# Chunks of 128 edges, fetched once and shared by neighbouring node tiles, in a graph network kernel

## The chip, the cores and the metric

One core of one Trainium2 chip runs the whole program in one launch. The metric is the device time in microseconds, here the median of three runs.

## The reference

Four graph layers, each with a residual and a layernorm, over 12500 nodes of 64 features (98 tiles of 128 nodes) and 212500 edges sorted by destination (100000 pairs in both directions and 12500 loops). Cut to what matters:

```python
# layer 0, twice: relational convolution, one matrix per edge type, mean over (type, dst)
msg  = x[src];  sums = segment_sum(msg, edge_type * N + dst);  mean = sums / max(cnt, 1)
agg  = einsum('rnc,rcd->nd', mean, W) + x @ root + bias
# layer 1: messages from an MLP of (x[src], x[dst], edge features), summed over dst, GRU
h    = relu(concat(x[src], x[dst], edge_attr) @ W1.T + b1);  agg = segment_sum(h @ W2.T + b2, dst)
# layer 2, three times: agg = segment_sum(x[src] * edge_weight, dst); MLP(agg + x)
# layer 3: sheaf diffusion; two 4x4 orthogonal maps per edge from an MLP of both ends, applied
#          to x[src], summed over dst
```

In layers 0 and 2 an edge's contribution is a row of a table in DRAM (`relation_table`, with one row per node and type, or `node_table`) times a weight per edge, summed over the edges of one destination. Those are the "plain gather passes": rel1, rel2, gin1, gin2, gin3. gin1 also counts how often each node is a source.

## The kernel before

**Steps.** `constants_and_plan` counts on the device where each node tile's edges begin. A step is up to 128 consecutive edges of one node tile: its first edge is the tile's first edge plus a multiple of 128, and a tile begins with a new step. All loops run over 1760 steps (`STEPS`), in 55 bodies (`BODIES`) of 8 groups (`BODY`) of 4 steps (`GROUP`). Steps past the last edge gather only padding, whose source is one fixed row (`PAD_SRC`).

**Alignment.** `align_edges` fills arrays of [128 edges, steps]: the gather rows `src_i` and `row_i`, the place in the tile `drel`, the weights `ew` and `norm`, the type `typ`. For each of 14 groups of 128 steps POOL reads 128 consecutive elements per step with an indirect DMA, for five arrays (L475); TensorE transposes them (L517 to L519), VectorE copies them out of PSUM (L501 to L508), and SP stores `places` for the sheaf pass.

**A plain pass** (`gather_pass`). POOL issues an indirect DMA per step (L550) that gathers 128 rows of 64 floats into a ring of 16 slots (`RING` = 4 groups). VectorE builds for each step a 128x128 matrix that has the edge's weight at its place (L612), TensorE multiplies it with the gathered rows into one of four PSUM banks (L675), and VectorE adds the result to the columns of the step's tile in `acc` (L601), whose number it reads from `tile_row` into a register. Before a group TensorE waits for its matrices (`built`), for its PSUM bank to be added (`added`) and for its rows (`gather0` to `gather3`). POOL waits before a group until the group four before it is used (`used`), and once per 16 steps for indices, which ScalarE copies (`copy_indices`, L570). In gin1 VectorE also builds two bf16 matrices per step (L707, L708), and TensorE counts the sources with them (L682).

**The other passes.** `message_pass` gathers in the same way, loads edge features with SP at the step's first edge (`start_row`), and has more matmuls per step (L803 to L842), among them eight per group whose operand is addressed by a register (L823). `sheaf_pass` works in batches of 16 steps, with 160 gathers in POOL's loop body (L1515). The stages stand one behind the other, each in a block that all engines leave together: plan, `weigh_relations`, `align_edges`, `relation_nodes`, rel1, and so on.

Of the kernel before, what the change touches and what calls it, by code (L numbers as in the profile page):

```python
# [29 lines left out]
P = 128  # L30
# [27 lines left out]
STEPS_P = PLAN_GROUPS * P  # L58
EPS = 1e-5
# [56 lines left out]

def wait_apart(eng, mem, sem, value):

    eng.wait_ge(sem, value)
    eng.sem_inc(mem.sems["waited"].sem, 1)  # L120
# [7 lines left out]
def constants_and_plan(nc, mem, dram):  # L128

    ctx = ExitStack()  # L130
    with ctx:
# [16 lines left out]
        step_f = sb("plan_step_f", [P, PLAN_GROUPS])  # L148
# [11 lines left out]
        tile_f = sb("plan_tile_f", [P, PLAN_GROUPS])  # L160
        start_f = sb("plan_start_f", [P, PLAN_GROUPS])
        rows_i = sb("plan_rows_i", [PLAN_GROUPS, 2, P], I32)
# [13 lines left out]
        def _(sp):  # L176
# [5 lines left out]
            for a in range(2):  # L182
                sp.dma_start(dram["plan_rows"][a].rearrange("(g s) -> g s", s=P), rows_i[:, a, :]).then_inc(stored.sem, 16)
            sp.wait_ge(stored.sem, stored.at(32))
            sp.dma_start(mem.tile_row[0:1, :], dram["plan_rows"][0:1, :]).then_inc(stored.sem, 16)
            sp.dma_start(mem.start_row[0:1, :], dram["plan_rows"][1:2, :]).then_inc(stored.sem, 16)
            sp.wait_ge(stored.sem, stored.at(64))
# [32 lines left out]
        def _(dve):  # L220
# [45 lines left out]
            nc.vector.tensor_tensor(steps_f[:, :], first[:, 1:TILES + 1], first[:, 0:TILES], ALU.subtract).then_inc(*link.next())  # L266
            dve.wait_ge(*link.done())
            nc.vector.tensor_scalar(steps_f[:, :], steps_f[:, :], float(P - 1), None, ALU.add).then_inc(*link.next())
            dve.wait_ge(*link.done())
            nc.vector.tensor_copy(steps_i[:, :], steps_f[:, :]).then_inc(*link.next())  # L270
            dve.wait_ge(*link.done())
            nc.vector.tensor_scalar(steps_i[:, :], steps_i[:, :], 7, None, ALU.arith_shift_right).then_inc(*link.next())
            dve.wait_ge(*link.done())
            nc.vector.tensor_copy(steps_f[:, :], steps_i[:, :]).then_inc(*link.next())
            dve.wait_ge(*link.done())
# [5 lines left out]
            nc.vector.scalar_tensor_tensor(offset[:, :], step0[:, 0:TILES - 1], -float(P), first[:, 1:TILES],  # L281
                                           ALU.mult, ALU.add).then_inc(*link.next())
# [5 lines left out]
            for g in range(PLAN_GROUPS):  # L288
# [6 lines left out]
                                               accum_out=start_f[:, g:g + 1]).then_inc(*link.next())  # L295
                dve.wait_ge(*link.done())
            nc.vector.scalar_tensor_tensor(start_f[:, :], step_f[:, :], float(P), start_f[:, :], ALU.mult, ALU.add).then_inc(*link.next())
            dve.wait_ge(*link.done())
            nc.vector.tensor_scalar(start_f[:, :], start_f[:, :], float(E), None, ALU.min).then_inc(*link.next())
            dve.wait_ge(*link.done())  # L300
            nc.vector.tensor_copy(mem.start_i[:, :], start_f[:, :]).then_inc(*link.next())
            dve.wait_ge(*link.done())
            nc.vector.tensor_scalar(mem.node0[:, :], tile_f[:, :], float(P), None, ALU.mult).then_inc(*link.next())
# [3 lines left out]
            nc.vector.tensor_copy(rows_i[:, :, :], rows_ps[0:PLAN_GROUPS, 0:2 * P].rearrange("g (a s) -> g a s", a=2)).then_inc(*link.next())  # L307
# [4 lines left out]
    loaded.passed(32), iotas.passed(7), counted.passed(3), counts_ready.passed(5), stored.passed(64)  # L312
# [122 lines left out]
def align_edges(nc, mem, dram):  # L435

    ctx = ExitStack()
    with ctx:
        sb = lambda name, shape, dt=F32: ctx.enter_context(nc.sbuf_tensor(name, shape, dt))  # L440
        raw_i = sb("align_raw_i", [P, 2, 3, P], I32)
        raw_w = sb("align_raw_w", [P, 2, 2, P])
        raw_f = sb("align_raw_f", [P, 2, 3, P])
        places = sb("align_places", [P, 2, P], BF16)
        start_now = sb("align_start", [P, 2], I32)
        ps = [ctx.enter_context(nc.psum_tensor(f"align_ps{j}", [P, 512], F32)) for j in range(2)]
        norm_ps = [ctx.enter_context(nc.psum_tensor(f"align_norm_ps{j}", [P, 512], F32)) for j in range(2)]
        sem = mem.sems
        gathered = [sem["gather0"], sem["gather1"]]
        chain, starts, raw_ready, turned, evacuated = (sem["dve_chain"], sem["made"], sem["dve_done"],  # L450
                                                       sem["pe_done"], sem["act_done"])
        places_ready, stored = sem["dve_done2"], [sem["store"], sem["store2"]]
        arrays = [dram["dst"], dram["src"], dram["typ"]]
        block = ctx.enter_context(nc.Block())

        @block.sync
        def _(sp):
            for j in range(2):
                sp.sem_inc(stored[j].sem, 16)
            with sp.Fori(0, PLAN_GROUPS // 2) as i:  # L460
                for j in range(2):
                    sp.wait_ge(places_ready.sem, places_ready.at(j + 1) + 2 * i)
                    sp.dma_start(dram["places"][bass.ds((2 * i + j) * P, P), :], places[:, j, :]).then_inc(stored[j].sem, 16)
            for j in range(2):
                sp.wait_ge(stored[j].sem, stored[j].at(16 + 16 * (PLAN_GROUPS // 2)))

        @block.gpsimd
        def _(pool):
            with pool.Fori(0, PLAN_GROUPS // 2) as i:
                for j in range(2):  # L470
# [41 lines left out]
        def _(pe):  # L512
            with pe.Fori(0, PLAN_GROUPS // 2) as i:
                for j in range(2):
                    pe.wait_ge(raw_ready.sem, raw_ready.at(j + 1) + 2 * i)
                    for a in range(3):
                        nc.tensor.transpose(ps[j][:, a * P:(a + 1) * P], raw_f[:, j, a, :], mem.ident[:, :])  # L517
# [1640 lines left out]
```

## Time and profile before

| | us |
|---|---|
| median of 3 runs | 17614.03 (17612.32 to 17614.83) |
| the profiled execution, and its span | 17612.94, 17611.1 |
| alignment | 230 to 358 |
| rel1, rel2 | 468 to 2702, 2812 to 5048 |
| message pass | 5175 to 7416 |
| gin1, gin2, gin3 | 7844 to 10080, 10255 to 12491, 12667 to 14903 |
| sheaf pass | 15200 to about 17511 |
| busy: POOL, PE, DVE, ACT | 11791, 9370, 7707, 2426 |

The passes' limits are the first gather's start and the last operation on VectorE (for the sheaf pass the last group's clearing matmul on TensorE). In the rows, PE is TensorE (PEld its weight loads), DVE VectorE, ACT ScalarE, POOL GpSimd and SP SyncE; an f32 matmul is two instructions. "idle before, releaser" is the time for which the engine stood idle ahead of the operation and what it waited for; "issue" is idle time with no wait that the profile shows.

### The profile page before, as it was taken

To read this page: it belongs to the slowest core of one execution; us is meant where nothing else is said; L and a number is where in the kernel's file an instruction comes from. 1 tells how busy PE (TensorE), PEld (TensorE's weight loads), DVE (VectorE), ACT (ScalarE), POOL (GpSimd) and SP (SyncE) were. 2 spreads that over 40 slices of the span, in tenths; PEclk is the share of its full clock that TensorE was granted. 3 is DMA by queue.
4 is the path that set the end of the run, shared out by engine and by line. 5 is a ranking of instruction groups with operands and counts; after the bars stand their busy time and mean duration, and the time that the engine had idled before them with its cause. 6 is when DMAs were issued, how large, how long until landed. Compare 5 with 4: busy or idle time off the path is not lost. (4 is left out here: it accounts for less than half of the span.)

```text
span 17611.1 us, 224691 instructions
## 1 busy us (share of the span) xinstructions
PE 9370.4 (53%) x45163; PEld 8099.9 (46%) x45164; DVE 7707.4 (44%) x32010; ACT 2426.3 (14%) x5584; POOL 11791.3 (67%) x12407
## 2 busy tenths in 40 slices
PE   2433334333358888864444453333533334788886
PEld 1333333333347777744444333333333333577775
DVE  6333334333333333236666523333233332588888
ACT  0000000000012222220000000000100000366664
POOL 1777775777747777517777657777477775377774
PEclk9555556555558787655555555555555555555555
DMA  2111113111122222301111211111211112122223
GB/s 73 41 26 26 26 26 81 26 26 26 26 29 39 39 39 39 30 15 26 26 26 26 24 25 26 26 26 26 22 26 26 26 26 21 45 67 66 66 66 46
DMA packets 614835, 614.52 MB, mean 35 GB/s; under 512 B 314031, under 2 KB 374612, under 8 KB 614518
## 3 DMA queue, kind: packets, MB, share of 16 engines
q0 software_dynamic: 396752, 438.90, 15.5%
q1 hardware_dynamic: 217766, 171.81, 3.4%
q8 instruction: 148, 2.42, 0.1%
q14 instruction: 169, 1.38, 0.0%
HBM read 531.95 MB, written 77.83 MB: 35 GB/s over the span
## 5 line engine op out<-in xcount | busy, mean ns | idle before, releaser
L550 POOL DMA_INDIRECT gin_rows<-node_table,gin_index_now x5280 | 5017.9, 950 | 2461.8 <-issue 1603.2
L675 PE MATMUL gin_ps<-gin_rows,gin_onehot 128*128 128x64 f32 x10560 | 2594.4, 427 | 3966.6 <-DMA gin_rows<-node_table,gin_index_now 3966.6
L675 PEld LDWEIGHTS gin_ps<-gin_rows,gin_onehot 128*128 128x128 f32 x10560 | 2350.9, 328 | 4227.2 <-DMA gin_rows<-node_table,gin_index_now 3690.7
L550 POOL DMA_INDIRECT rel_rows<-relation_table,rel_index_now x3520 | 3343.8, 950 | 1329.5 <-issue 1067.8
L675 PE MATMUL rel_ps<-rel_rows,rel_onehot 128*128 128x64 f32 x7040 | 1726.2, 427 | 2757.1 <-DMA rel_rows<-relation_table,rel_index_now 2757.1
L675 PEld LDWEIGHTS rel_ps<-rel_rows,rel_onehot 128*128 128x128 f32 x7040 | 1567.0, 328 | 2916.3 <-DMA rel_rows<-relation_table,rel_index_now 2183.5
L601 DVE TENSOR_TENSOR acc<-acc,gin_ps 128x64 f32 x5280 | 1148.0, 217 | 3843.1 <-PE gin_ps L675 3842.8
L550 POOL DMA_INDIRECT msgp_rows<-message_table,msgp_index_now x1764 | 1666.8, 945 | 706.7 <-issue 521.0
L601 DVE TENSOR_TENSOR acc<-acc,rel_ps 128x64 f32 x3520 | 763.9, 217 | 2964.3 <-PE rel_ps L675 2964.1
L1515 POOL DMA_INDIRECT sheaf_rows<-sheaf_table,sheaf_index_now x1760 | 1693.9, 962 | 542.9 <-issue 518.6
L612 DVE TENSOR_SCALAR gin_onehot<-iota,gin_drel_now,gin_weight_now 128x128 f32<-128x128 f32 x5280 | 1855.1, 364 | 0.2 <-issue 0.2
L612 DVE TENSOR_SCALAR rel_onehot<-iota,rel_drel_now,rel_weight_now 128x128 f32<-128x128 f32 x3520 | 1235.8, 362 | 0.0
L601 DVE TENSOR_TENSOR acc<-acc,msgp_ps 128x65 f32 x1760 | 393.7, 224 | 1531.3 <-PE msgp_ps L842 1514.7
L570 ACT ACTIVATE gin_index_now<-src_i 128x16 int32 x330 | 71.0, 216 | 6506.5 <-PE gin_ps L675 6477.5
L570 ACT ACTIVATE rel_index_now<-row_i 128x16 int32 x220 | 47.4, 216 | 4342.4 <-PE rel_ps L675 4316.4
L823 PEld LDWEIGHTS msgp_pre_ps<-dst_side,msgp_turned_hot 128*128 128x128 f32 x3528 | 607.9, 243 | 48.1
L818 PE MATMUL msgp_pre_ps<-msgp_feature_w,msgp_features 128*128 128x256 f32 x882 | 384.8, 527 | 374.8 <-DMA msgp_rows<-message_table,msgp_index_now 324.6
L1550 ACT ACTIVATE sheaf_onehot<-iota,sheaf_drel_now 128x128 f32<-128x128 f32 x1760 | 526.4, 387 | 396.5 <-PE sheaf_sum_ps L1671 396.5
L842 PE MATMUL msgp_ps<-msgp_messages,msgp_onehot 128*128 128x65 f32 x3520 | 580.9, 319 | 0.0
L823 PE MATMUL msgp_pre_ps<-dst_side,msgp_turned_hot 128*128 x3528 | 565.9, 317 | 0.0
L842 PEld LDWEIGHTS msgp_ps<-msgp_messages,msgp_onehot 128*128 128x128 f32 x3520 | 544.1, 235 | 0.0
L610 DVE TENSOR_SCALAR msgp_onehot<-iota,msgp_drel_now 128x128 f32<-128x128 f32 x1760 | 518.6, 299 | 0.0
(324 smaller groups left out, 13842.0 us busy)
## 6 DMA issues: line engine op xcount, KB each, us to landing
gin_rows<-node_table,gin_index_now POOLq DMA_INDIRECT x5280
rel_rows<-relation_table,rel_index_now POOLq DMA_INDIRECT x3520
sheaf_places<-places SPq DMA_DIRECT2D x110, 512.0 KB
relation_table<-rel_table SPq DMA_DIRECT2D x52, 1024.0 KB, 4.2
msgp_features<-in_features SPq DMA_DIRECT2D x1764, 16.0 KB
msgp_rows<-message_table,msgp_index_now POOLq DMA_INDIRECT x1764
sheaf_rows<-sheaf_table,sheaf_index_now POOLq DMA_INDIRECT x1760
node_table<-mlp_staged SPq DMA_DIRECT2D x52, 128.0 KB, 2.0
```

What stands on the lines that cost most here:

```text
L550: nc.gpsimd.indirect_dma_start(out=rows[:, slot * width:(slot + 1) * width], out_offset=None, in_=table, in_offset=bass.IndirectOffsetOnAx ...
L570: nc.scalar.activation(index_now[:, half * n:(half + 1) * n], index[:, bass.ds(i * BSTEPS + half * n, n)], ACT.Copy).then_inc(index_ready. ...
L601: nc.vector.tensor_tensor(columns, columns, ps[j % RING][:, u * width:(u + 1) * width], ALU.add).then_inc(added.sem, 1)
L610: ins = nc.vector.tensor_scalar(out, mem.iota[:, :], place, None, ALU.is_equal)
L612: ins = nc.vector.tensor_scalar(out, mem.iota[:, :], place, weight, ALU.is_equal, ALU.mult)
L675: ins = nc.tensor.matmul(ps[j % RING][:, u * C:(u + 1) * C], onehot[:, slot, :], rows[:, slot * C:(slot + 1) * C], start=True, stop=True)
L818: nc.tensor.matmul(out[:, 0:GROUP * C], features[:, g % RING, :], feature_w[:, :], start=True, stop=False, skip_group_check=True)
L823: ins = nc.tensor.matmul(out[:, u * C:(u + 1) * C], turned_hot[:, g % 2, u, :], mem.dst_side[:, bass.ds(tiles[u] * C, C)], start=False, st ...
L842: ins = nc.tensor.matmul(ps[j % RING][:, u * W:(u + 1) * W], onehot[:, slot, :], messages[:, j % 2, u, :], start=True, stop=True)
L1515: nc.gpsimd.indirect_dma_start(out=rows[:, slot * TROW:(slot + 1) * TROW], out_offset=None, in_=dram["sheaf_table"], in_offset=bass.Indire ...
L1550: ins = nc.scalar.activation(onehot[s % 2][:, u, :], mem.iota[:, :], ACT.Abs, scale=-1.0, bias=drel_now[:, s % 2, u:u + 1])
```

## The change

A step becomes a pair of a chunk and a node tile. Chunks are fixed: chunk c is edges 128c to 128c+127. A tile gets a step for every chunk that holds an edge of it, so a chunk on the border of two tiles is used by two neighbouring steps, with matrices that pick out the one or the other tile's edges (the places of the others lie outside 0 to 127).

The plain passes fetch each of 1664 chunks (`CHUNKS`) once, in 13 bodies of 128 gathers, into a ring of 128 slots; POOL may be seven groups ahead of TensorE. TensorE still does 1760 steps. It loads the slots of 16 steps into registers at a time (`slots_of_steps`) from a row that SP loads at the start of the pass, and for the first 52 of 55 bodies waits, before group g, for chunk group g; the last three bodies wait for no gathers. `src_i` and `row_i` are now by chunk, a new `step_src` by step for the message and sheaf passes, which gather per step as before. `align_edges` loads the five arrays whole, with the chunk as the partition (`norm` in two pieces on a semaphore of its own), and moves rows to steps by f32 matmuls with 0/1 matrices: step s of group g takes its chunk from group g or g-1 of the chunks.

Cut to its core (gin1's counting, moved as it stands into `tally`, and renamed buffers are left out; in the alignment `spread_out` is two products of the identity on VectorE, and on TensorE a wait for them and one matmul):

```diff
@@ constants
+CHUNKS = -(-E // (GROUP * P)) * GROUP
+SLOTS = P
+LEAD = (SLOTS - (TILES - 1) - GROUP) // GROUP
+CHUNK_BODY = SLOTS // GROUP
+CHUNK_BODIES = CHUNKS // SLOTS
+GATHERED_BODIES = CHUNKS // BSTEPS
@@ constants_and_plan: a tile's steps, and the chunk of a step
-            nc.vector.tensor_tensor(steps_f[:, :], first[:, 1:TILES + 1], first[:, 0:TILES], ALU.subtract).then_inc(*link.next())
...
+            nc.vector.tensor_scalar(floor_i[:, :], floor_i[:, :], 7, None, ALU.arith_shift_right).then_inc(*link.next())
...
+            nc.vector.tensor_tensor(steps_f[:, :], steps_f[:, :], floor_f[:, 0:TILES], ALU.subtract).then_inc(*link.next())
...
-            for a in range(2):
+            for a in range(3):
                 sp.dma_start(dram["plan_rows"][a].rearrange("(g s) -> g s", s=P), rows_i[:, a, :]).then_inc(stored.sem, 16)
+            nc.vector.tensor_scalar(rows_i[:, 2, :], rows_i[:, 1, :], SLOTS * P - 1, None, ALU.bitwise_and).then_inc(*link.next())
+            nc.vector.tensor_scalar(rows_i[:, 2, :], rows_i[:, 2, :], 1, None, ALU.arith_shift_right).then_inc(*link.next())
@@ align_edges: SP
+            sp.dma_start(src_i[:, :, :], chunks("src")).then_inc(loaded.sem, 16)
+            sp.dma_start(typ_i[:, :, :], chunks("typ")).then_inc(loaded.sem, 16)
+            sp.dma_start(dst_i[:, :, :], chunks("dst")).then_inc(loaded.sem, 16)
+            sp.dma_start(ew[:, :, :], chunks("ew")).then_inc(loaded.sem, 16)
...
@@ align_edges: POOL
-                    for a, array in enumerate(arrays + [dram["ew"], dram["norm"]]):
-                        nc.gpsimd.indirect_dma_start(...)
@@ align_edges: TensorE, for each of 14 groups g
+            def select(out, data, g, j, stop=True, turn=False):
+                pairs = ([(before[:, j, :], data[:, g - 1, :])] if g else []) + [(here[:, j, :], data[:, g, :])]
+                for n, (choice, values) in enumerate(pairs):
+                    left, right = (choice, values) if turn else (values, choice)
+                    ins = nc.tensor.matmul(out, left, right, start=n == 0, stop=stop and n == len(pairs) - 1)
+                nc.tensor.transpose(index_ps[j][:, 0:P], src_f[:, g, :], mem.ident[:, :])
+                nc.tensor.transpose(index_ps[j][:, P:2 * P], row_f[:, g, :], mem.ident[:, :]).then_inc(turned.sem, 1)
+                if g + 1 < G:
+                    spread_out(g + 1)
+                pe.wait_ge(chosen.sem, chosen.at(g + 1))
+                select(place_ps[j][:, 0:P], dst_f, g, j, stop=False)
+                nc.tensor.matmul(place_ps[j][:, 0:P], minus[:, :], tile_spread[:, j, :], start=False, stop=True)
+                select(place_ps[j][:, P:2 * P], dst_f, g, j, stop=False, turn=True)
+                nc.tensor.matmul(place_ps[j][:, P:2 * P], tile_spread[:, j, :], minus[:, :], start=False, stop=True)
+                select(value_ps[j][:, 0:P], src_f, g, j)
+                select(value_ps[j][:, P:2 * P], ew, g, j)
+                select(value_ps[j][:, 2 * P:3 * P], norm, g, j).then_inc(moved.sem, 1)
@@ align_edges: ScalarE copies src_i, row_i, step_src, ew, norm out of PSUM; VectorE, for each g
+                dve.wait_ge(broadcast.sem, broadcast.at(g + 1))
+                if g:
+                    nc.vector.tensor_scalar(before[:, j, :], chunk_ps[j][:, 0:P], mem.step_f[:, g - 1:g], None, ALU.is_equal)
+                nc.vector.tensor_scalar(here[:, j, :], chunk_ps[j][:, 0:P], mem.step_f[:, g:g + 1], None, ALU.is_equal).then_inc(chosen.sem, 1)
+                if g + 1 < G:
+                    spread_out(g + 1)
+                dve.wait_ge(moved.sem, moved.at(g + 1))
+                dve.wait_ge(stored[j].sem, stored[j].at(16 * (g // 2 + 1)))
+                nc.vector.tensor_copy(mem.drel[:, cols], place_ps[j][:, 0:P])
+                nc.vector.tensor_copy(places[:, j, :], place_ps[j][:, P:2 * P]).then_inc(placed.sem, 1)
@@ gather_pass: POOL
+        with pool.Fori(0, CHUNK_BODIES) as i:
+            for m in range(CHUNK_BODY):
+                if m % (CHUNK_BODY // 2) == 0:
+                    wait_apart(pool, mem, index_ready.sem, index_ready.at(m // (CHUNK_BODY // 2) + 1) + 2 * i)
+                wait_apart(pool, mem, used.sem, used.at(CHUNK_USED0 + m - LEAD) + CHUNK_BODY * i)
+                for u in range(GROUP):
+                    slot = GROUP * m + u
+                    nc.gpsimd.indirect_dma_start(
+                        out=rows[:, slot * C:(slot + 1) * C], out_offset=None, in_=table,
+                        in_offset=bass.IndirectOffsetOnAxis(ap=index_now[:, slot:slot + 1], axis=0),
+                    ).then_inc(sem[f"gather{m % BODY}"].sem, 16)
@@ gather_pass: SP
+            sp.dma_start(slot_row[0:1, :], dram["plan_rows"][2:3, :]).then_inc(loaded.sem, 16)
@@ gather_pass: TensorE
+            def body(i, before, gathering):
+                for j in range(BODY):
+                    if j % RING == 0:
+                        slots = slots_of_steps(nc, slot_row, PE_ENGINE, i * BSTEPS + GROUP * (j + BODY * before), RING * GROUP)
+                    pe.wait_ge(built.sem, built.at(GROUP * (j + 1 + BODY * before)) + BSTEPS * i)
+                    pe.wait_ge(added.sem, added.at(GROUP * (j + 1 + BODY * before)) + BSTEPS * i)
+                    if gathering:
+                        pe.wait_ge(landed.sem, landed.at(16 * GROUP) + 16 * GROUP * i)
+                    for u in range(GROUP):
+                        k = GROUP * (j % RING) + u
+                        ins = nc.tensor.matmul(ps[j % RING][:, u * C:(u + 1) * C], onehot[:, k, :],
+                                               rows[:, bass.ds(slots[k], C)], start=True, stop=True)
+                    ins.then_inc(used.sem, 1)
+            with pe.Fori(0, GATHERED_BODIES) as i:
+                body(i, 0, True)
+            with pe.Fori(0, BODIES - GATHERED_BODIES) as i:
+                body(i, GATHERED_BODIES, False)
```

## Rows read from the trace of the kernel before

**Rows 1.** The page, part 1: each engine's busy us, share of the span, instructions.

```profile
PE 9370.4 (53%) x45163; PEld 8099.9 (46%) x45164; DVE 7707.4 (44%) x32010; ACT 2426.3 (14%) x5584; POOL 11791.3 (67%) x12407
```

**Rows 2.** Groups by line: count, busy us, mean ns, idle before and its releasers.

```profile
L550 POOL DMA_INDIRECT gin_rows<-node_table,gin_index_now x5280 | 5017.9, 950 | 2461.8 <-issue 1603.2 <-ACT gin_index_now L570 840.4 <-PE gin_ps L675 18.2
L550 POOL DMA_INDIRECT rel_rows<-relation_table,rel_index_now x3520 | 3343.8, 950 | 1329.5 <-issue 1067.8 <-ACT rel_index_now L570 247.6 <-PE rel_ps L675 14.1
...
L1515 POOL DMA_INDIRECT sheaf_rows<-sheaf_table,sheaf_index_now x1760 | 1693.9, 962 | 542.9 <-issue 518.6 <-DVE typ L1740 10.1 <-DVE ew L1740 8.2
```

**Rows 3.** Timeline of rel1: start us, length us, engine, line, operation.

```profile
1002.87 0.22 DVE L601 TENSOR_TENSOR acc<-acc,rel_ps 128x64 f32 x1 [3.49 <-PE rel_ps L675]
...
1003.21 0.96 POOL L550 DMA_INDIRECT rel_rows<-relation_table,rel_index_now  x1 [0.30 <-issue]
1003.26 0.21 DVE L601 TENSOR_TENSOR acc<-acc,rel_ps 128x64 f32 x1
...
1005.71 1.97 PE L675 MATMUL rel_ps<-rel_rows,rel_onehot 128*128 128x64 f32 x8 [3.07 <-DMA rel_rows<-relation_table,rel_index_now]
```

**Rows 4.** Tile view, gathers: count, ns min/median/max, first and last start.

```profile
L550 POOL DMA_INDIRECT rel_rows<-relation_table,rel_index_now x1695: 940/944/1030, 2811.9 to 4939.0; - x189
...
L550 POOL DMA_INDIRECT msgp_rows<-message_table,msgp_index_now x1717: 940/944/1006, 5174.5 to 7319.2; - x191
```

**Rows 5.** Timeline, end of rel2, TensorE and VectorE.

```profile
5031.38 1.94 PE L675 MATMUL rel_ps<-rel_rows,rel_onehot 128*128 128x64 f32 x8 [4.78 <-DMA rel_rows<-relation_table,rel_index_now]
...
5044.33 1.97 PE L675 MATMUL rel_ps<-rel_rows,rel_onehot 128*128 128x64 f32 x8 [4.24 <-DMA rel_rows<-relation_table,rel_index_now]
...
5047.84 0.34 DVE L612 TENSOR_SCALAR rel_onehot<-iota,rel_drel_now,rel_weight_now 128x128 f32<-128x128 f32 x1
```

**Rows 6.** Windows of rel2: engines' busy us (count), granted clock, DMA share, GB/s.

```profile
4900.00:4940.00 40.00, 15.69 (x64) 14.24 (x64) 13.45 (x67) 0.43 (x2) 30.35 (x32) 0.50 0.14 26
4980.00:5020.00 40.00, 12.06 (x51) 10.96 (x50) 10.37 (x50) 0.21 (x1) 27.41 (x29) 0.50 0.89 20
```

**Rows 7.** Timeline of the sheaf pass, TensorE: 16 matmul instructions in a row.

```profile
15403.30 3.67 PE L1671 MATMUL sheaf_sum_ps<-ew,sheaf_onehot 128*128 128x64 f32 x16 [0.19 <-DVE ew L1740]
```

**Rows 8.** Timeline of gin1, VectorE: first and last operation of a group.

```profile
8504.73 0.22 DVE L601 TENSOR_TENSOR acc<-acc,gin_ps 128x64 f32 x1 [2.08 <-PE gin_ps L675]
...
8507.40 0.25 DVE L708 TENSOR_SCALAR gin_high_hot<-iota_h,gin_high_now 128x104 bf16<-128x104 bf16 x1
```

**Rows 9.** Timeline of the message pass: register-addressed matmuls; last VectorE operation.

```profile
6002.65 1.81 PE L823 MATMUL msgp_pre_ps<-dst_side,msgp_turned_hot 128*128 x8
...
7415.75 0.28 DVE L610 TENSOR_SCALAR msgp_onehot<-iota,msgp_drel_now 128x128 f32<-128x128 f32 x1
```

**Rows 10.** Timeline, end of the sheaf pass: back-transposes of three batches.

```profile
17405.62 1.11 PE L1642 MATMUL sheaf_back_ps<-ident,sheaf_hidden 128*128 128x128 f32 x4 [2.19 <-ACT sheaf_hidden L1561]
...
17425.96 0.90 PE L1642 MATMUL sheaf_back_ps<-ident,sheaf_hidden 128*128 128x128 f32 x3 [2.15 <-ACT sheaf_hidden L1561]
...
17459.74 1.06 PE L1642 MATMUL sheaf_back_ps<-ident,sheaf_hidden 128*128 128x128 f32 x4
```

**Rows 11.** Timeline of the alignment: its first gather and its last copy.

```profile
230.99 0.94 POOL L475 DMA_INDIRECT align_raw_i<-in_dst,align_start  x1 [208.29 <-DVE align_start L485]
...
357.93 0.28 DVE L508 SCALAR_TENSOR_TENSOR row_i<-align_ps,typ 128x128 f32 x1
```

**Rows 12.** Timeline of the start, VectorE: load wait, conversion, two-operand pass.

```profile
19.63 0.15 DVE L234 CAST plan_head<-plan_head_i 128x1 f32<-128x1 int32 x1 [16.68 <-DMA xs<-in_x]
...
57.17 1.03 DVE L374 CAST norm_dst_f<-norm_dst_i 128x1662 f32<-128x1662 int32 x1 [7.32 <-DMA norm_beside_i<-in_dst]
...
62.32 3.81 DVE L387 SCALAR_TENSOR_TENSOR norm_in_end<-norm_dst_f,norm_mask 128x1662 f32<-128x1662 f32 x2
```

**Rows 13.** Timeline of the relation stage: the same four instructions, early and later.

```profile
366.69 2.18 PE L1033 MATMUL rel_table_ps<-rel_w,rel_h_turned 64*128 64x512 f32 x4 [0.23 <-ACT rel_h_turned L995]
...
371.96 1.13 PE L1033 MATMUL rel_table_ps<-rel_w,rel_h_turned 64*128 64x512 f32 x4
```

More of the change, by code:

```diff
@@ L114, in tiles_of_steps, with slots_of_steps @@
     return values
+def slots_of_steps(nc, row, engine, first, count):
+    _, values = nc.values_load_multi_w_load_instructions(
+        row[0:1, bass.ds(first, count)], engines=[engine], min_val=0, max_val=(SLOTS - 1) * C,
+        skip_runtime_bounds_check_because="the plan takes a chunk's number modulo the slots")
+    return values
 def wait_apart(eng, mem, sem, value):
@@ L438, in align_edges @@
     ctx = ExitStack()
+    G = PLAN_GROUPS
     with ctx:
[L440 to L446, printed above, removed]
@@ L447, in align_edges @@
-        norm_ps = [ctx.enter_context(nc.psum_tensor(f"align_norm_ps{j}", [P, 512], F32)) for j in range(2)]
-        sem = mem.sems
[L449 to L453, printed above, removed]
+        sb = lambda name, shape, dt=F32: ctx.enter_context(nc.sbuf_tensor(f"align_{name}", shape, dt))
@@ new lines, in align_edges @@
+        here = sb("here", [P, 2, P])
+        before = sb("before", [P, 2, P])
+        places = sb("places", [P, 2, P], BF16)
+        ps = lambda name: [ctx.enter_context(nc.psum_tensor(f"align_{name}_ps{j}", [P, 512], F32)) for j in range(2)]
+        chunk_ps, place_ps, value_ps, index_ps = ps("chunk"), ps("place"), ps("value"), ps("index")
+        sem = mem.sems
+        loaded, normed, cleared, chain = sem["load"], sem["load1"], sem["made"], sem["dve_chain"]
+        ready, spread, chosen, placed = sem["dve_done"], sem["dve_done2"], sem["dve_done3"], sem["placed"]
@@ L715, in _ @@
                 nc.vector.tensor_scalar(mem.src_scale[:, :], source_ps[:, 0:TILES_P], 1.0, None, ALU.add).then_inc(hots.sem, 1)
-    pass_ends(mem)
-    sem["index_ready"].passed(2 * BODIES), sem["dve_chain"].passed(2 * BODIES), built.passed(STEPS + GROUP * lag)
+    groups = BODY * BODIES
+    for q in range(BODY):
+        sem[f"gather{q}"].passed(16 * CHUNKS // BODY)
+    used.passed(CHUNK_USED0 + groups), added.passed(ADDED0 + GROUP * groups), loaded.passed(16)
+    index_ready.passed(1 + 2 * CHUNK_BODIES), sem["dve_chain"].passed(2 * BODIES), built.passed(STEPS + GROUP * lag)
     if count_sources:
@@ L743, in _ @@
             dve.wait_ge(*link.done())
-            nc.vector.tensor_copy(mem.typ[:, 0:STEPS], part[:, :]).then_inc(*link.next())
+            nc.vector.tensor_copy(mem.row_i[:, 0:STEPS].bitcast(F32), part[:, :]).then_inc(*link.next())
             dve.wait_ge(*link.done())
```

275 lines of the change are left out of this document (155 added, 120 removed).

## The prediction, made before the changed kernel ran

> **What bounds the kernel now.** I read the page's table of busy time first: GpSimd (POOL) is the busiest engine with 11791 of 17611 us, and no engine is near full [rows 1]. The groups by line say where that goes: 8800 of its gathers belong to the five plain passes (rel twice, gin three times), 1760 to the sheaf pass, and the message pass has 1764 like them; each is 950 to 962 ns busy, and most of the idle time ahead of them is "issue", some 303 ns each [rows 2]. So a plain pass should be a train of gathers that nobody holds up. The timeline of one group of four steps shows it: a gather starts every 1.25 us, TensorE waits for DMA, and VectorE waits for TensorE [rows 3]. The tile's view gives the rate: 1694 intervals from 2811.9 to 4939.0 are 1.2557 us each [rows 4]; the same view of the other four passes gives 1.2540 to 1.2559, and I use 1.255. A group costs 5.02 us, of which TensorE needs 1.97 and VectorE about 1.6.
>
> The end of a pass is different. Counting the reference's destinations gives 1707 steps in use before; the other 53 of 1760 gather 128 times the one padding row. There two groups of matmuls take 12.95 us, from 5031.38 to 5044.33 [rows 5], and the DMA share rises from 0.14 to 0.89 while fewer bytes move [rows 6]. So a gather of one repeated row takes some 1.66 us of DMA (6.5 to 6.75 us for four in that stretch), more than its issue. The second pass lasts from 2811.9 to 5048.2, 2236.3 us [rows 4, 5]; the first, fourth and fifth took 2234.7, 2236.4 and 2235.9 by the same reading, and gin1 2236.6. My model of it, 1707 x 1.255 + 53 x 1.66 + 6 = 2236, fits.
>
> **The plain passes.** After, a pass issues 1664 gathers, 1661 of them with edges, and still computes 1760 steps. Issue of the last starts at 1663 x 1.255 = 2087 us. Landing normally follows some 2.5 us after its start (a gather started at 1003.21, its matmul at 1005.71 [rows 3]); chunk 1660 has 20 edges and 108 paddings and three more are all padding, at 1.66 us each, so group 415 runs at about 2092. TensorE waits for the chunk group of its own number although it needs chunks up to 97 slots older, so it cannot run ahead and save those fetches' time: inside the pass nothing is gained but the rate stays 5.02 us per group. The gain all lies at the end: 24 groups without gathers.
>
> Their price is not in the trace as such, since nowhere do TensorE and VectorE run a plain pass unhindered. From below: VectorE's four pairs at 0.39 us = 1.56 us [rows 3]. From above: TensorE and VectorE strictly in turns, from the last matmul at 5044.33 to the last build at 5048.18, 3.85 us [rows 5]. Four buffers let them overlap, so I take TensorE's own pitch: 16 matmul instructions in 3.67 us in the sheaf pass, 0.22 each with the drain taken off, 8 of them 1.77 [rows 7], plus 0.13 for waits: 1.9 us. A plain pass is then 2092 + 24 x 1.9 + 3.85 = 2141.5 against a mean of 2235.8: 94 us less, four times 377.
>
> gin1 also builds the source counts on VectorE, from 8504.73 to the last one's start at 8507.40 and its 0.16 us of pitch, 2.83 us per group [rows 8]; with 2.9 the pass is 2092 + 69.6 + 3.9 = 2165.5 against 2236.6: 71 us less. Together 448.
>
> Work that is added inside the passes: TensorE loads 16 slots into registers every four groups and addresses its moving operand by register. It has 3.05 us to spare in each 5.02 us group. The message pass loads four registers per group and does eight register-addressed matmuls in 1.81 us [rows 9], no more than the eight plain ones of a group here (1.97 us [rows 3]). I price it at nothing; the cover is TensorE's wait for DMA, and if that cover went, everything TensorE needs beyond 5.02 us per group would be paid 416 times per pass. The row of slots is loaded by SP at the pass's start while TensorE waits 6 us for the first gathers. The new waits on `index_ready` come twice per 64 gathers instead of every 16; ScalarE copies 64 indices half a ring ahead, and behind them on POOL stand only gathers whose slots are free. The `used` wait allows seven groups instead of four, so it can only loosen. POOL's loop body grows from 32 to 128 gathers; sheaf's has 160, and its "issue" gaps are 518.6 us over 1760, 295 ns each, no more than elsewhere [rows 2]. Low end nothing; high end sheaf's 962 ns busy instead of 950, 12 ns over 8320 gathers, 100 us; I take nothing, since sheaf's rows are also half as wide again.
>
> **Message and sheaf pass.** They still gather once per step, but steps in use are now 1756 of 1760: 49 slow padding gathers become ordinary. The message pass ends at 7416.0 [rows 9]; 1716 intervals, nearly all before the padding, took 2144.7 us from 5174.5, 1.2498 each [rows 4]. 1763 of them are 2203.4; add 2.5 to land, 3.3 for eight padding gathers in a row, and 7 to 9 from join to the last add: 2218 against 2241.5, 23 less. In the sheaf pass the batches' back-transposes are 20.3 us apart and at the padding 33.8 [rows 10]: 13.4 less.
>
> **Alignment.** Now 230 to 358.1: 70 element gathers on POOL, from 231.0, and the last copy at 357.9 [rows 11]. It is replaced by five loads, 4.5 MB in pieces of 512 B, and 14 rounds of matmuls. The nearest load is x, 3.4 MB in pieces of 256 B, for which VectorE waits 16.7 us [rows 12], about 0.2 MB per us: 18 us for the four arrays that VectorE waits for. Three conversions and a multiply-add over 1792 columns scale from 1.03 and 1.9 us over 1662 [rows 12] to 5.4 us. So matmuls start near 255. A round has 12 f32 matmuls of 128 columns, two instructions each, and some transposes: 24 x 0.22 = 5.3 us at the slow pitch, then 0.2 for the semaphore, two copies from PSUM (0.5), two comparisons (0.5), two products (0.4) and a broadcast matmul (0.45), each of VectorE's at 0.2 to 0.28 [rows 11], in all 7.7 us. At the fast pitch (1.13 us for four instructions instead of 2.18 in the relation stage [rows 13]) it is 5.0. 14 rounds end at 363 or 325, with 3 us for the last store 366 or 328. 
>
> The Trainium skill, "TensorE: Matmul & The Clock Gate", section "Part 1: The HAM clock gate", says that the array is throttled by default and that sustained activity releases it. By it the alignment would end at 328 instead of 345, and the tails would speed up; the relation stage agrees (2.18 us, then 1.13 for the same four instructions [rows 13]).
>
> The plan gains one DMA and two small operations and loses two: 1 us more. Everything else is moved data: `typ` becomes `row_i` or `src_i` reused, at no time.
>
> **Sum.** 448 + 23 + 13 + 13 - 1 = 496. The profiled run took 17612.9, 1.1 us below the median of the three: 17613 - 496 = 17117, as a median 17118.
>
> **Rivals.**
> (a) TensorE fast: fast pitch in alignment (-17) and in the tails, where VectorE then sets 1.6 us per group (4 x 24 x 0.3 = 29): 17072. For it, the relation stage [rows 13]; against it, the gather passes' 0.50 from which the tails start [rows 6]. 0.15.
> (b) TensorE and VectorE take turns in the tail: 3.85 instead of 1.9, 5.1 instead of 2.9 in gin1: 187 + 53 more, 17358. Against it: four PSUM banks and 16 one-hots. 0.06.
> (c) Overheads at high ends: alignment until 388 (rounds of 9.5 us) 43 more, tails at 2.6 instead of 1.9 (4 x 24 x 0.7) 67 more, or POOL's 12 ns, 100 more: up to about 17235 where two of them meet in part. 0.14.
> (d) Slower: the register loads and register-addressed operands stretch TensorE's group beyond POOL's 5.02 us, so that TensorE becomes the bound of 2080 groups. It loses from 5.02 + 496/2080 = 5.26 us on; at 5.5 us it would be 18116. It speaks for it that one wait now stands behind 16 loads on TensorE; against it, 1.97 us of matmuls, and loads of four to sixteen values elsewhere that leave no gap. 0.03.
> (e) The slow end of a pass is not the repeated row's but comes with the end of any pass: then the last 53 gathers keep their 0.41 us of excess, 5 x 22 us, and the 36 us of message and sheaf don't come either: 17264. Against it, the bytes per us fall there while the DMA share rises [rows 6]. 0.02.
>
> **How the numbers follow.** Forecast 0.60 with 17075 to 17165; (a) 0.15, (b) 0.06, (c) 0.14, (d) 0.03, (e) 0.02. To leave out no more than 0.2 the range goes from 17055 to 17240. The measurement can tell about 0.2%, 35 us, from no change; all but (d) lie far beyond: faster 0.96, same 0.01, slower 0.03.
>
> **What would show it.** Right: 8320 gathers in the groups of the plain passes, still at 1.25 us; TensorE waiting for DMA every 5.0 us, then 24 groups about 1.9 us apart at DMA share near 0; each plain pass near 2142 us, gin1 2166; no stretch of DMA share 0.9 at the ends of message and sheaf pass; relation stage starting near 345. Wrong: "issue" gaps above 303 ns on POOL or waits for `used`; TensorE groups that start late with the data landed; a slot-load gap in the tail every fourth group; alignment rounds above 8 us.

## The result, and the profile after

17130.32 us median (17119.74 to 17134.71, 4 runs) against 17614.43 us (17612.32 to 17617.23, 4 runs): ratio 0.9724, interval 0.9707 to 0.9741. The profiled run took 17119.74 us, span 17117.9: 493.2 us less than the profiled run before. The forecast for the median was 17118, 12 us below the measured one. That closeness is in part luck: errors of 12 to 28 us in its terms cancel, as told below.

The page, busy times and the groups of gathers, where [rows 1, 2] stood:

```profile
PE 9359.8 (55%) x45475; PEld 8106.7 (47%) x45476; DVE 7735.7 (45%) x31963; ACT 2341.5 (14%) x5227; POOL 11284.6 (66%) x11857
...
L713 POOL DMA_INDIRECT gin_rows<-node_table,gin_index_now x4992 | 4753.7, 952 | 2451.3 <-issue 1520.3
...
L713 POOL DMA_INDIRECT rel_rows<-relation_table,rel_index_now x3328 | 3161.9, 950 | 1584.8 <-issue 1013.6
...
L1640 POOL DMA_INDIRECT sheaf_rows<-sheaf_table,sheaf_index_now x1760 | 1699.1, 965 | 554.0 <-issue 522.7
```

There are 8320 plain gathers instead of 8800, each as long as before (950 to 952 ns), with the same 0.30 us of issue. The end of rel2, in the timeline of TensorE and of VectorE, and in windows (columns as in [rows 6]), where [rows 5, 6] stood:

```profile
4773.56 1.96 PE L789 MATMUL rel_ps<-rel_rows,rel_onehot 128*128 x8 [5.32 <-DMA rel_rows<-relation_table,rel_index_now]
4775.86 20.73 PE L789 MATMUL rel_ps<-rel_rows,rel_onehot 128*128 x96 [0.34 <-issue]
```

```profile
4790.40 0.22 DVE L672 TENSOR_TENSOR acc<-acc,rel_ps 128x64 f32 x1 [0.31 <-issue]
...
4792.35 0.22 DVE L672 TENSOR_TENSOR acc<-acc,rel_ps 128x64 f32 x1 [0.31 <-issue]
```

```profile
4735.00:4770.00 35.00, 13.76 (x56) 12.48 (x56) 11.87 (x59) 0.00 (x0) 26.54 (x28) 0.50 0.16 26
4780.00:4820.00 40.00, 38.12 (x168) 36.37 (x168) 32.41 (x160) 0.00 (x0) 0.00 (x0) 0.50 0.00 0
```

At the end of the pass no stretch of 0.8 to 0.9 DMA share is left (at the end of the message pass one of 10 us is: 0.81 from 7140 to 7150). In its place is a tail without gathers, in which TensorE is busy for 38.12 of 40.00 us at the clock of 0.50, and VectorE's groups stand 1.95 us apart. The alignment, timeline of VectorE, and the relation stage behind it, timeline of TensorE ([rows 11, 13]):

```profile
269.99 0.29 DVE L591 COPY drel<-align_place_ps 128x128 f32<-128x128 f32 x1 [3.26 <-PE align_value_ps L520]
...
274.64 0.29 DVE L591 COPY drel<-align_place_ps 128x128 f32<-128x128 f32 x1 [3.26 <-PE align_value_ps L520]
```

```profile
325.31 2.18 PE L1157 MATMUL rel_table_ps<-rel_w,rel_h_turned 64*128 64x512 f32 x4 [0.21 <-ACT rel_h_turned L1119]
...
333.62 2.08 PE L1157 MATMUL rel_table_ps<-rel_w,rel_h_turned 64*128 64x512 f32 x4
...
339.05 1.13 PE L1157 MATMUL rel_table_ps<-rel_w,rel_h_turned 64*128 64x512 f32 x4
```

A round of the alignment takes 4.65 us, and the stage behind it starts on the slow pitch again. By stages, first gather to last operation of VectorE for a pass:

| us | before | after | change | forecast |
|---|---|---|---|---|
| start to the load of the relation weights | 358.5 | 318.4 | -40.1 | -12 |
| from there to rel1 | 109.1 | 110.2 | +1.1 | 0 |
| rel1, rel2, gin2, gin3 | 2234.7, 2236.2, 2236.3, 2235.8 | 2144.3, 2146.0, 2146.4, 2146.7 | -359.6 | -377 |
| gin1 | 2236.6 | 2177.7 | -58.9 | -71 |
| tables between rel2 and the message pass | 126.4 | 110.4 | -16.0 | 0 |
| message pass | 2241.6 | 2220.1 | -21.5 | -23 |
| sheaf pass | 2315.3 | 2318.2 | +2.9 | -13 |
| all else | | | -1.1 | 0 |

### The profile page after: what moved, and what is told of

Same layout as the page of the kernel before. It is cut to its first block and busy times, and to the rows that moved or that the text cites. A ratio compares the mean times of both kernels' runs of the same rounds, so it can differ in the third digit from the quotient of the medians.

```text
span 17117.9 us, 229962 instructions
## 1 busy us (share of the span) xinstructions
PE 9359.8 (55%) x45475; PEld 8106.7 (47%) x45476; DVE 7735.7 (45%) x31963; ACT 2341.5 (14%) x5227; POOL 11284.6 (66%) x11857
## 5 line engine op out<-in xcount | busy, mean ns | idle before, releaser
L713 POOL DMA_INDIRECT gin_rows<-node_table,gin_index_now x4992 | 4753.7, 952 | 2451.3 <-issue 1520.3
L789 PE MATMUL gin_ps<-gin_rows,gin_onehot 128*128 x10560 | 2586.6, 427 | 3714.1 <-DMA gin_rows<-node_table,gin_index_now 3704.1
L713 POOL DMA_INDIRECT rel_rows<-relation_table,rel_index_now x3328 | 3161.9, 950 | 1584.8 <-issue 1013.6
L789 PE MATMUL rel_ps<-rel_rows,rel_onehot 128*128 x7040 | 1722.6, 427 | 2572.0 <-DMA rel_rows<-relation_table,rel_index_now 2567.9
```

Source lines behind the costliest of these rows:

```text
L713: nc.gpsimd.indirect_dma_start(out=rows[:, slot * C:(slot + 1) * C], out_offset=None, in_=table, in_offset=bass.IndirectOffsetOnAxis(ap=in ...
L789: ins = nc.tensor.matmul(ps[j % RING][:, u * C:(u + 1) * C], onehot[:, k, :], rows[:, bass.ds(slots[k], C)], start=True, stop=True)
```

## The experiments

The kernel before had medians of 17634, 17610 and 17632 us on the chips of the three sets (1 to 4, 5 to 8, 9 and 10), so times are compared within a set or by ratio, and stages by the profiles. Experiments 2, 5, 6, 7, 9 and 10 are one run each. The length of a gather also differs a little between profiles: its median is 944 ns in nine of the twelve and 947 ns in experiments 1, 4 and 10, in every pass, also in the message pass, whose code is the same in all. In the tile view of experiment 4 (the same group has 940/944/1006 in [rows 4]):

```profile
L621 POOL DMA_INDIRECT msgp_rows<-message_table,msgp_index_now x1764: 942/947/1007, 4875.1 to 7084.6; - x196
```

Over the 1664 gathers of a plain pass 3 ns are 5 us, so differences of 3 to 6 us per pass between such profiles are not put down to an edit.

**1. Only the repeated row taken away, in the kernel before.**

```diff
         padded[:E] = x
+        if fill == PAD_SRC:
+            padded[E:] = N + np.arange(length - E) % (NODES_P - N)
```

> The kernel before, but the paddings of the source array point to 812 different unused node rows instead of all to one row; the output is the same. Theory: the slow end of every gather pass before is the price of fetching one row 128 times. Then the last 53 gathers of each plain pass lose their 0.41 us of excess (22 us a pass, 5 passes), the message pass loses 23 us, and the sheaf pass 13 us: 17614 - 146 = 17468, and the DMA share at the end of a pass stays near 0.14 instead of 0.89. Rival 1: the slow end comes with the end of any pass: 17614, DMA share 0.9 again. For the sheaf pass, which got no shorter in the changed kernel (2318 us against 2315): if its own engines set its length whatever the paddings do, it stays at 2315 here and the sum is 17481; if the new plan of steps is what took the 13 us back, it is 2302 here.

Measured: 17488.96 us, ratio 0.992 (0.9903 to 0.9936): 145 us less. The five plain passes are 17 to 21 us shorter, the message pass 25, the sheaf pass 14 (2301.3). The end of rel2, in windows:

```profile
4860.00:4900.00 40.00, 15.69 (x64) 14.24 (x64) 13.43 (x66) 0.43 (x2) 30.30 (x32) 0.50 0.14 26
4940.00:4990.00 50.00, 19.60 (x80) 17.81 (x80) 16.77 (x82) 0.43 (x2) 37.81 (x41) 0.50 0.12 26
```

The DMA share stays at 0.12 to 0.14 to the end. So the slow end was the repeated row's and rival (e) falls. A change of one line on the host gives 145 us, where the whole change gave 484.

**2. The tail left out, so that the last node tiles miss their sums.**

```diff
-            with pe.Fori(0, BODIES - GATHERED_BODIES) as i:
-                body(i, GATHERED_BODIES, False)
...
-            with dve.Fori(0, BODIES) as i:
+            with dve.Fori(0, GATHERED_BODIES) as i:
```

> The changed kernel without the 24 groups of steps per plain pass that stand behind the last gather (TensorE and VectorE both stop after 416 groups, so the last node tiles miss their sums and the source counts miss theirs). Theory: the tail is paid in full, because nothing else of the pass is left to run: 24 groups of 2.05 us in four passes (49 each) and of 3.3 us in gin1 (79), in all 276 us: 17130 - 276 = 16854. Rival: part of that tail is hidden under the landing of the last gathers or moves into the next stage; then the gain is under 200 us and a pass's last matmul to the next stage grows.

Measured: 16846.11 us in its one run, 279 below the profiled run of experiment 3 on the same chip (17125.07). The plain passes take 2095.1, 2096.1, 2096.9 and 2097.0, gin1 2102.3: 49 to 50 less each than in the changed kernel and 75 in gin1, 274 in all, where the first theory said 276. The sheaf pass is 13 us shorter than in experiment 3 as well (2302.3 instead of 2314.9), for another reason (below). The tail is paid in full.

**3. Constant slots, which are the wrong ones near tile boundaries.**

```diff
-                                               rows[:, bass.ds(slots[k], C)], start=True, stop=True)
+                                               rows[:, slots[u]:slots[u] + C], start=True, stop=True)
```

> The changed kernel with the ring's slots of a plain pass as constants of a body of 32 groups, so that TensorE neither loads slot numbers nor addresses its operand by register (it multiplies the wrong chunks near tile boundaries; the work is otherwise the same). Theory: the slot numbers cost nothing, inside the pass because GpSimd sets 1.255 us per gather, and in the tail because VectorE sets 1.95 us per group: 17130, within 10 us, each pass as long as in the changed kernel. Rival: TensorE's loads of 16 slots every fourth group and its register addressing show in the tail, at 0.1 to 0.3 us per group, 24 groups and 5 passes: 12 to 36 us less; or they delay the release of slots in the pass, then the rate falls below 1.254 us per gather.

Measured: 17146.05 us, ratio 0.9724 (0.9708 to 0.974), the changed kernel's own. Four plain passes are within 3.5 us of it (2147.8, 2146.8, 2145.5, 2147.5); gin1 is 7 us shorter (2170.7), 4 of them in the tail. So the slot numbers are free except in gin1, the pass in which TensorE also counts the sources. Rival (d) falls.

**4. 20 of the 24 tail groups moved under the gathers.**

```diff
+SEGMENTS = [(0, 0, 2, 32, 32), (64, 64, 5, 64, 68), (384, 404, 1, 32, 32)]  # gather group, group, times, gather groups, groups
...
+                    order = [n for m in range(groups) for n in ([None, m] if m % 16 == 0 else [m])]
```

> The changed kernel with 20 of the 24 gather-free groups of each plain pass moved under the gathers: from gather group 64 to 384, TensorE computes one extra group ahead of every 16 gather groups (17 groups per 16), and GpSimd's and ScalarE's waits count accordingly; the chunks that an extra group needs have landed by then with this graph's destinations (it would not hold for every graph). Theory: TensorE and VectorE have over half of each 5.02 us free, so the extra groups cost nothing there, and 20 groups of 2.05 us in four passes and of 3.3 us in gin1 go from the end: 164 + 66 = 230 us less, 16900. Rival: the extra group delays the release of slots, so that GpSimd waits for TensorE once in 16 groups (2 us each, 20 times per pass, 200 us given back): about 17100. Rival: the twice as long loop bodies of GpSimd and TensorE (256 gathers, 68 groups) cost instruction fetches, seen as issue gaps above 0.30 us.

Measured: 16913.31 us, ratio 0.9592 (0.9576 to 0.9608), 233 below experiment 3. The plain passes are 35.5 to 37.8 us shorter than in the changed kernel, gin1 60.8: 208 in all; another 14 are the sheaf pass's (2300.5 instead of 2314.9). The timeline of TensorE in gin2 shows an extra group, without a wait of its own:

```profile
10538.25 1.96 PE L801 MATMUL gin_ps<-gin_rows,gin_onehot 128*128 x8 [3.04 <-DMA gin_rows<-node_table,gin_index_now]
10543.36 3.67 PE L801 MATMUL gin_ps<-gin_rows,gin_onehot 128*128 x16 [3.15 <-DMA gin_rows<-node_table,gin_index_now]
10548.35 1.96 PE L801 MATMUL gin_ps<-gin_rows,gin_onehot 128*128 x8 [1.32 <-DMA gin_rows<-node_table,gin_index_now]
```

The 22 us that lack to 230 are in the gathers, which take 3 to 6 us more per pass (953 to 955 ns busy instead of 950 to 952). That is the size of the difference between profiles named above, and the message pass shows it too, so no cost of the extra groups is seen. GpSimd waited 6 us in all for `used`, so the first rival falls. This version beats both kernels; it is right only where the chunks that an extra group needs have landed by then, as they have with this graph's destinations.

**5 and 6. The alignment: its matmuls twice, and idle time added.**

```diff
+                for twice in range(2):
+                    select(place_ps[j][:, 0:P], dst_f, g, j, stop=False)
```

> The changed kernel with ten of the twelve f32 matmuls of each alignment round, and the two with the minus operand, done twice into the same PSUM columns (same result): 22 more TensorE instructions per round, 14 rounds. The alignment took 87 us in the changed kernel, from its start to the load of the relation weights, where I forecast 115. Theory: it was short because TensorE had its fast pitch (0.11 us per instruction) from the first round on and TensorE sets the round: 22 x 0.11 x 14 = 34 us more, 121 in all. Rival 1: TensorE is slow (0.22) there and the rest of the round is shorter than I thought: 68 us more. Rival 2: VectorE, ScalarE or the stores set the round: under 15 us more.

Measured: the relation weights load at 348.9 instead of 318.4: 30.5 us more. The trace has 272 TensorE instructions more, 20 in each round and 12 in the first (not 22 as expected): 0.11 us each. So TensorE sets the length of the alignment, at the fast pitch.

```diff
+                for filler in range(4):
+                    dve.wait_ge(chain.sem, chain.at(3 + 4 * g + filler))
+                    nc.vector.tensor_copy(typ_i[:, :, :], src_f[:, :, :]).then_inc(chain.sem, 1)
```

> The changed kernel with four conversions over 1792 columns (1.1 us each, 4.6 us together) added on VectorE ahead of the comparisons of each alignment round (their results are not used), so that TensorE idles that much longer in each of 14 rounds. Theory: TensorE keeps the fast pitch with gaps of this size: rounds of 4.7 + 4.6 = 9.3 us, 64 us more than the 87 of the changed kernel. Rival: with over 4 us idle in each round it falls back to the slow pitch (0.22 us per instruction), as I had half assumed for gaps of 2 us; some 24 instructions per round then cost 2.7 us more: 100 us more in all.

Measured: the weights load at 404.0, 86 us more: between the theory's 64 and the rival's 100. Timeline of ScalarE (first copy of each of four rounds) and windows:

```profile
292.73 0.28 ACT L557 ACTIVATE step_src<-align_value_ps 128x128 int32<-128x128 f32 x1 [9.49 <-PE align_value_ps L520]
304.52 0.28 ACT L557 ACTIVATE step_src<-align_value_ps 128x128 int32<-128x128 f32 x1 [10.84 <-PE align_value_ps L520]
...
337.03 0.28 ACT L557 ACTIVATE step_src<-align_value_ps 128x128 int32<-128x128 f32 x1 [9.56 <-PE align_value_ps L520]
347.41 0.28 ACT L557 ACTIVATE step_src<-align_value_ps 128x128 int32<-128x128 f32 x1 [9.43 <-PE align_value_ps L520]
```

```profile
275.00:305.00 30.00, 16.10 (x84) 15.24 (x84) 14.23 (x29) 2.39 (x13) 0.00 (x0) 0.73 0.01 3
305.00:335.00 30.00, 13.33 (x68) 12.86 (x69) 16.56 (x29) 2.39 (x13) 0.00 (x0) 0.72 0.02 4
```

Rounds take 10.0 to 11.8 us, where 4.65 + 4.47 = 9.1 would be the fast pitch throughout and 2.7 more the slow one, and the windows of that stage show a clock of 0.72 to 0.81 where the changed kernel had 1.00. With 4.5 us more idle per round, TensorE runs part of them at each level: in the round from 298.6 to 304.5 its pairs of instructions start 0.43 us apart throughout, at the end of the rounds before and behind it 0.22 us apart.

**7. Every matmul of the plain passes twice.**

```diff
-                    for u in range(GROUP):
+                    for u in [*range(GROUP), *range(GROUP)]:
```

> The changed kernel with every matmul of the plain passes done twice into the same PSUM columns (same result), 3.8 instead of 1.97 us of TensorE per group. It prices the cover that my forecast named. Theory: in the passes TensorE's group stays under the 5.02 us of four gathers, so the rate stays 1.255 us per gather; only the 24 groups of the tail get longer, from 2.05 to about 3.8 us each in four passes (42 us each) and from 3.3 to 4.6 in gin1 (31), 199 us in all: 17130 + 199 = 17330. Rival: TensorE releases the slots 1.8 us later in each group and GpSimd then waits for it: seven groups of lead should cover that, but if they don't, 416 groups x 5 passes at up to 1.8 us are up to 3700 us more.

Measured: 17249.87 us, 120 above the changed kernel's median instead of 200. The ends grow by 34 us a pass (23 in gin1), 159 in all: a group takes 3.4 us. But the passes' gathers get faster, 2080.0 to 2081.9 us instead of 2085.9 to 2094.0. The tail of gin2, timeline of TensorE and windows:

```profile
12109.78 70.61 PE L789 MATMUL gin_ps<-gin_rows,gin_onehot 128*128 x330
```

```profile
12130.00:12150.00 20.00, 20.00 (x96) 20.00 (x95) 9.66 (x48) 0.00 (x0) 0.00 (x0) 0.50 0.00 0
12150.00:12170.00 20.00, 20.00 (x96) 20.00 (x95) 9.66 (x49) 0.00 (x0) 0.00 (x0) 0.50 0.00 0
```

So inside a pass TensorE can do twice the work for nothing. It still stands idle for 1.05 to 1.66 us ahead of each group, and the groups of rel1 start 5.00 us apart. The trace names VectorE for three in four of these waits, but the operation named works on the group before and only happens to end then: the kernel's waits ask for VectorE's work of four groups earlier. What 5.00 us fits is four gathers. In the tail, where nothing covers it, TensorE sets the pace and the work is paid.

**8. Experiment 4, paddings spread, tile numbers 16 at a time.**

```diff
+                    if j % RING == 0:
+                        tiles = tiles_of_steps(nc, mem, DVE_ENGINE, i * BSTEPS + GROUP * j, RING * GROUP)
```

> The kernel with the extra groups under the gathers (one per 16 gather groups), with the paddings of the source array spread over 812 unused rows, and with VectorE loading the tile numbers of 16 steps at once instead of 4. Theory: against the interleaved version alone, four padding gathers at the end of each plain pass and up to eight in the message pass get 0.4 us cheaper each and land sooner: 5 x 4 + 6 = 26 us less; the tile numbers save 0.3 us in each group only where VectorE sets the pace, which are the last few groups of a pass: 1 us per pass. 16913 - 31 = 16880, ratio to before 0.957. Rival: fewer but larger loads of tile numbers put a longer gap ahead of every fourth group and change nothing: 16887.

Measured: 16861.28 us, ratio 0.9578 (0.9562 to 0.9594): the fastest. Plain passes are 5 to 8 us and the message pass 10 us shorter than in experiment 4. Of that, 3 to 6 us in each pass are the gathers, with a median of 944 instead of 947 ns; the ends behind the last gather are 2 to 3 us shorter in a plain pass and 4.5 in the message pass.

**9 and 10. Its two additions alone, on the changed kernel.**

> The changed kernel with the paddings of the source array spread over 812 unused node rows (same output). Theory: what is left of the repeated row goes: 3.8 padding gathers at the end of each plain pass and 8 at the end of the message pass, 0.4 us each, and what stands in the queue behind them; the last landing of a plain pass comes 2 to 3 us earlier: each plain pass 2 to 3 us, the message pass 6 us shorter, 18 us in all, 17112. Also for the sheaf pass: five kernels with the changed kernel's loops had a lower rate of gathers late in it (2314 to 2318 us long), and the kernel before with spread paddings 2301; if the padding row had to do with it, it is 2302 here, and if the program's loops have, it stays at 2314 or more.

Measured: 17115.44 us. The plain passes lose 0.8 to 3.2 us each, the message pass 7.2, together 17. The sheaf pass keeps its 2317.2, so the paddings are not the cause of its length.

> The changed kernel with VectorE loading the tile numbers of 16 steps at once every fourth group of a plain pass instead of 4 in each group. In the tail of rel1 VectorE's groups were 1.95 us apart, four pairs of 0.39 and an issue gap of 0.31 us. Theory: that gap is the loads' and VectorE sets the tail, so three of four groups get 0.3 us shorter until TensorE's 1.8 us of matmuls set it: 24 x 0.15 = 3.6 us less per plain pass, 0.3 x 18 = 5 in gin1, 20 us in all. Rival: TensorE's pitch of 1.93 us sets the tail, then nothing changes in four passes and 5 us go in gin1 alone.

Measured: 17124.51 us. The end of a plain pass gets 2 to 3 us shorter and gin1's 0.7 longer; the gathers' 3 to 5 us more are again the difference between profiles. The timeline of VectorE and of TensorE in the tail of rel2:

```profile
4790.57 0.22 DVE L673 TENSOR_TENSOR acc<-acc,rel_ps 128x64 f32 x1 [1.05 <-PE rel_ps L790]
```

```profile
4807.93 7.08 PE L790 MATMUL rel_ps<-rel_rows,rel_onehot 128*128 x32 [0.25 <-DVE acc L673]
4816.19 7.08 PE L790 MATMUL rel_ps<-rel_rows,rel_onehot 128*128 x32 [1.17 <-DVE acc L673]
```

VectorE now stands still for 1.05 us ahead of every fourth group (1.5 where the columns are copied) instead of 0.31 ahead of each, and TensorE waits for VectorE as before. (The trace names TensorE for the gap of 1.05 us, but by its own rows TensorE had that group ready by 4788.7.) So the rival of experiment 8 comes near the truth: one load of 16 numbers costs nearly as much as four loads of 4. In the ends, the shortening of experiment 8 against 4 is of the size of the paddings' in experiment 9.

## Why the prediction was right, and where it was not

- **The bound.** Right: 1.254 to 1.259 us per gather, 1.254 to 1.256 before, and every gather that went took its time along. TensorE waits for DMA in each group, and with its work doubled it still stands idle ahead of each (experiment 7).
- **The slow end.** Right (experiment 1), at 17 to 21 us a pass instead of 22; the gathers of that profile are among the longer ones, which is 5 us.
- **The tail in four passes.** Forecast 54.5 us from the last issue to the end, measured 57.8 to 58.4. The term of 1.9 us per group was 2.07 (49.6 / 24, the changed kernel against experiment 2). I had taken TensorE's pitch, but VectorE sets the pace: its four pairs and a gap of 0.31 us make 1.95, and its copies every eighth group the rest. The gap is the load of four tile numbers, which I had said elsewhere leaves none (rival (d)); loading 16 at once saves little of it (experiment 10). 4 x 4.4 = 17 us too much was forecast.
- **gin1.** The term of 2.9 us per group was 3.1 (75 / 24), and its gathers took 2094.0 instead of 2087: 12 us missed, 7 of them the slot numbers that I had priced at nothing (experiment 3). The cover that I named, TensorE's wait for DMA, is absent in the tail, where 4 of the 7 fall.
Two slips of the working matter little beside that: the terms that it lists for a round add up to 7.35 us at the slow pitch and not 7.7 (about 4.8 at the fast one), and the middle of 328 and 366 is 347.
- **The tables before the message pass.** Forecast 0, measured 16 less. They run the same instructions in all twelve profiles and took 126.2 to 126.6 us in eight, and 104.1 to 119.3 in four, among them the changed kernel's. Windows of that stage after; before, all of it was at 0.50:

```profile
4880.00:4900.00 20.00, 20.00 (x90) 17.26 (x89) 7.06 (x17) 6.90 (x16) 0.00 (x0) 0.50 0.23 52
4900.00:4920.00 20.00, 18.41 (x137) 16.67 (x137) 8.32 (x22) 8.82 (x21) 0.00 (x0) 0.89 0.29 66
```

  The clock rose there in some profiles and not in others of nearly the same program. That is no gain of the change.
- **The sheaf pass.** The forecast 13.4 us came at its end (84.7 us from last gather to last sum before, 71.4 after), but its gathers took 16.2 us more, 2246.8 instead of 2230.6. The rate falls from 236 or 237 gathers in 300 us to 231 to 234, from some 1200 us into the pass on. Seven profiles with the changed kernel's plain loops show it (2314.2 to 2318.2 us), four others don't (2300.4 to 2302.3: experiments 1, 2, 4, 8). Its own code, the plan and the paddings are excluded by 2, 4 and 9. What differs is seen in the profiles. In all twelve TensorE pauses with "issue" once per body of ten batches. The pause is 3.8 to 4.8 us on average in the seven and 2.8 to 3.2 in the four and in the kernel before, and these pauses stand 206.3 to 206.8 us apart instead of 204.8 to 204.9: 15 to 20 us over 11 bodies. GpSimd runs ahead of that at first; from 1343 us into the pass it waits 2.9 us for VectorE in each body, four times. Why the pause is longer in the seven stays open. TensorE's pause some 1500 us into the pass, in the timelines before and after, and one such wait of GpSimd, after:

```profile
16700.27 0.79 PE L1628 MATMUL sheaf_pre_ps<-sheaf_rows,ident 128*128 128x128 f32 x2 [3.20 <-issue]
```

```profile
16216.17 0.79 PE L1753 MATMUL sheaf_pre_ps<-sheaf_rows,ident 128*128 128x128 f32 x2 [4.18 <-issue]
...
16253.63 0.94 POOL L1640 DMA_INDIRECT sheaf_rows<-sheaf_table,sheaf_index_now  x1 [2.94 <-DVE src_i L1865]
```

So the errors were 28 and 16 us one way (start, tables) and 17, 12 and 16 the other (four tails, gin1, sheaf pass), with 1.5 for the message pass. That they cancel is luck, and the closeness of the forecast owes much to it.

## What to carry to other kernels

Where the engine that issues the gathers sets the pace, removing gathers pays in full only if the work that they fed does not end up behind the last one. Here 274 us of such a tail were left, and 208 of them could be hidden by letting the consumer take an extra group now and then. Before a restructuring, look at a stretch where the rate changes while bytes fall and the DMA share rises: paddings that point to one row cost 145 us, and one line took them away. And compare unchanged stages over several profiles: two of them moved by 16 us here, and a gather by 3 ns, with no edit to them.

## What the runs showed of the hardware

- A gather that fetches one row of DRAM 128 times takes some 1.6 us in a train of such gathers (12.95 us for eight, at a DMA share of 0.89 [rows 5, 6]), more than the 1.25 us of its issue; with the fetches spread over 812 rows the share stays at 0.12 to 0.14 and the train keeps the pace of the issue (experiment 1).
- The gathers of a plain pass took 0.3 to 0.6% less time when TensorE's work was doubled: 946 to 947 ns busy on average instead of 950 to 954, pass by pass (experiment 7). The median is 944 in both, and the message pass took 945 in both. Why was not tried.
- Loading 4 tile numbers into registers left 0.31 us of issue on VectorE, loading 16 left 1.05 us (the changed kernel, experiment 10).
